# Attention block: the output's turn through ScalarE and GpSimd, masked maxima on VectorE, loads in parts

## The diff under test

The product with V, turned so that queries are on the partitions again, was a slot in VectorE's list of maxima (two reciprocals and two products, read from PSUM). It now has two places of its own: TensorE turns each half at another unit, ScalarE copies it to SBUF (`oq`), VectorE takes one reciprocal of both halves, and GpSimd multiplies. Diagonal pieces that stand alone in a slot (8 of the 19 slots of a quad) are no longer masked by four small matmuls; VectorE adds a tile of 0 and -1e30 and takes the maximum in one instruction per bank, and writes the sums back to PSUM. Diagonal pieces that share a slot are masked by matmuls as before. The semaphores of the two banks of a slot and of a unit become one. The slots are spread over the units by other weights. Loads of a quad in the loop go in four parts, each issued when the part before has landed. At the start SyncE issues the first load before the last stores, and the row sends before the second load; the load of the output weights moves to the end.

```diff
+LOAD_COLS = 430
+
 def spread():
-    out, done, cols = [], 0, [unit_cols(u)[1] for u in range(NU)]
+    out, done, cols = [], 0, []
     for u in range(NU):
-        at = [sum(cols[:u]) + cols[u] * (j + 1) / 2 for j in range(2)]
-        for a in at:
-            upto = round(NRED * a / sum(cols))
-            out.append(range(done, upto))
-            done = upto
+        w = unit_cols(u)[1]
+        pair = w if unit_pairs(u) == 2 else 2 * max(w, LOAD_COLS)
+        cols += [pair, QH * unit_cols((u - LAG) % NU)[1] + (pair if unit_pairs(u) == 2 else 0)]
+    for k in range(2 * NU):
+        upto = round(NMAX * sum(cols[:k + 1]) / sum(cols))
+        out.append(range(done, upto))
+        done = upto
     return out
...
+TURN_U = [6, NU]
+NORM_U = 2
+INV_R = 2
...
# QuadLoads
-    def load(self, sp, n, s, q, k):
+    def load(self, sp, n, s, q, k, base=None):
         for tile, t in ((k, 1), (q, 0)):
             for g in range(2):
...
+                if base is not None and (t, g) != (1, 0):
+                    sp.wait_ge(self.loaded[s], base + 16 * (len(TERMS) + 1) * (2 * (1 - t) + g))
+                    sp.sem_inc(self.part_seen, 1)
...
# project_stage, GpSimd
+                pool.memset(causal[:, :], 0.0).then_inc(causal_set, 1)
+                pool.wait_ge(causal_set, 1)
+                pool.affine_select(out=causal[:, :], in_=causal[:, :], compare_op=ALU.is_ge, fill=MASKED, base=CW - P,
+                                   pattern=[[-1, CW]], channel_multiplier=1).then_inc(causal_set, 1)
...
# attend_stage, SyncE
-                for k in range(2):
-                    turner.sync(sp, *turner.last_pair(k))
-                for s in range(1, BUFS):
-                    quad_in.load_rows(sp, qT[s], kT[s])
                 quad_in.load(sp, 1, 1, qT[1], kT[1])
-                for k in range(2, turner.UP):
+                for k in range(turner.UP):
                     turner.sync(sp, *turner.last_pair(k))
...
-                quad_in.load(sp, 2, 2, qT[2], kT[2])
-                turner.stored(sp, TILES)
-                sp.dma_start(wo_raw[:, :, :], w_out.rearrange("(t p) d -> p t d", p=P)).then_inc(wo_in, 16)
                 def step(n, s, i, left):
                     for c in sorted(range(2), key=lambda c: ROWS_U[c]):
                         if has_rows(left, c):
                             sp.wait_ge(exp_done, exp_number(n, left, ROWS_AT[c]) + 1)
                             send_rows((s + ROWS_Q[c]) % BUFS, c)
+                        if left == FIRST and c == 0:
+                            for k in range(1, BUFS):
+                                quad_in.load_rows(sp, qT[k], kT[k])
+                    if left == FIRST:
+                        quad_in.load(sp, 2, 2, qT[2], kT[2])
+                        turner.stored(sp, TILES)
+                    if left == 1:
+                        sp.dma_start(wo_raw[:, :, :], w_out.rearrange("(t p) d -> p t d", p=P)).then_inc(wo_in, 16)
                     if BUFS <= left < FIRST:
                         sp.wait_ge(exp_done, exp_number(n, left, EXP_AT[NU1 - 1, unit_pairs(NU1 - 1) - 1]) + 2)
-                        quad_in.load(sp, n + BUFS, s, qT[s], kT[s])
+                        quad_in.load(sp, n + BUFS, s, qT[s], kT[s], base=(i + 1) * LOADS)
...
# GpSimd, at unit NORM_U of the next quad
+                def normalise(at, before):
+                    pool.wait_ge(inv_done, before + 1)
...
+                    pool.tensor_tensor(dst, o[:, :, :, 0:HD], inv[:, :, :].unsqueeze(3).broadcast_to([P, 2 * 4, QH, HD]),
+                                       ALU.mult).then_inc(normed, 1)
...
# ScalarE, at the units TURN_U
+                def take_turned(n, left, c):
+                    act.wait_ge(turned, 2 * n + c + 3)
...
+                        act.wait_ge(normed, n + 1)
+                        act.activation(oq[:, c, :], ring[TURN_AT[c] % RING], ACT.Copy).then_inc(exp_done, 1)
...
# TensorE, maxima_slot
-                    if diag and not several:
-                        for j in range(2):
-                            for g in range(2):
-                                mm = mask(j, g, banks[g][:, w - P:w], P, False, j == 1)
-                                if j == 1:
-                                    mm.then_inc(red_out[g], 1)
+                    mm.then_inc(red_out, 1)
...
# VectorE, maxima
+                    v.wait_ge(red_out, slot + 1)
+                    one_diag = n == 1 and kc == qb // 4
...
                     for g in range(2):
-                        v.wait_ge(red_out[g], slot + 1)
                         src = banks[g][:, 0:n * w]
+                        if one_diag:
+                            v.tensor_tensor_reduce(src, src, causal[:, CW - w:CW], 1.0, MASKED, ALU.add, ALU.max,
+                                                   top[:, g, p, e:e + 1]).then_inc(red_done, 1)
+                            continue
...
-                def normalise(n, slot, banks):
-                    for c in range(2):
-                        v.wait_ge(red_out[c], slot + 1)
-                        o = banks[c].rearrange("p (b h x) -> p b h x", b=4, h=QH)
-                        v.reciprocal(inv[:, 4 * c:4 * c + 4, :], o[:, :, :, HD]).then_inc(inv_done, 1)
-                        v.wait_ge(inv_done, 2 * n + c + 1)
-                        dst = attn[:, bass.ds(n, 1), 4 * c:4 * c + 4, :].rearrange("p a b (h d) -> p (a b) h d", h=QH)
-                        v.tensor_tensor(dst, o[:, :, :, 0:HD], inv[:, 4 * c:4 * c + 4, :].unsqueeze(3).broadcast_to([P, 4, QH, HD]),
-                                        ALU.mult).then_inc(red_done, 1)
+                def invert(upto):
+                    v.wait_ge(exp_done, upto)
+                    o = oq[:, :, :].rearrange("p c (b h x) -> p (c b) h x", b=4, h=QH)
+                    v.reciprocal(inv[:, :, :], o[:, :, :, HD]).then_inc(inv_done, 1)
```

More of the change, by code:

```diff
@@ L99 @@
 HEAD = 4
-TURN_R, NRED = 18, NMAX + 1
 FIRST, LAST = QUADS, 0
 def slot_at(r):
-    i = HEAD + r - (r > TURN_R)
-    return 1 + i // NMAX, i % NMAX
+    return 1 + (HEAD + r) // NMAX, (HEAD + r) % NMAX
 def slot_of_end(end):
-    return next(r for r in range(NRED) if r != TURN_R and slot_at(r)[1] == end)
+    return next(r for r in range(NMAX) if slot_at(r)[1] == end)
 def has_slot(left, r):
-    return r == TURN_R or slot_at(r)[0] <= left or left == LAST and r in WO_SLOTS
+    return slot_at(r)[0] <= left or left == LAST and r in WO_SLOTS
 def has_unit(left, u):
     return left < FIRST if u < NU1 else left >= 1
+LOAD_COLS = 430
 def spread():
-    out, done, cols = [], 0, [unit_cols(u)[1] for u in range(NU)]
+    out, done, cols = [], 0, []
     for u in range(NU):
-        at = [sum(cols[:u]) + cols[u] * (j + 1) / 2 for j in range(2)]
-        for a in at:
-            upto = round(NRED * a / sum(cols))
-            out.append(range(done, upto))
-            done = upto
+        w = unit_cols(u)[1]
[5 more added lines that the diff above has]
+        done = upto
     return out
 SPREAD = spread()
-assert SPREAD[-1].stop == NRED
+assert SPREAD[-1].stop == NMAX
 def after_slot(r):
@@ L159, in places @@
 def places():
-    exp_at, rows_at, red_at, owner, n_exp = {}, {}, {}, {}, 0
+    exp_at, rows_at, turn_at, red_at, owner, n_exp = {}, {}, {}, {}, {}, 0
     at = 0
-    for u in range(NU):
+    for u in range(NU + 1):
+        if u in TURN_U:
+            turn_at[TURN_U.index(u)], owner[at] = at, ("exp", n_exp)
+            at, n_exp = at + 1, n_exp + 1
+        if u == NU:
+            break
         for c in range(2):
@@ L179, in places @@
                     at += 1
-    return exp_at, rows_at, red_at, owner, n_exp
-EXP_AT, ROWS_AT, RED_AT, OWNER, FULL_E = places()
+    return exp_at, rows_at, turn_at, red_at, owner, n_exp
+EXP_AT, ROWS_AT, TURN_AT, RED_AT, OWNER, FULL_E = places()
 PLACES = -(-len(OWNER) // RING) * RING
-FULL_X = FULL_E - 2
+FULL_X = FULL_E - 4
 def has_rows(left, c):
@@ L197, in has_place @@
         return has_slot(left, number // 2)
+    if at in TURN_AT.values():
+        return True
     if at in ROWS_AT.values():
@@ L221, in red_base @@
     if left == LAST:
-        return HEAD + (QUADS - 1) * NRED + count(1, "red") // 2
-    return (n + 1) * NRED + HEAD
+        return HEAD + (QUADS - 1) * NMAX + count(1, "red") // 2
+    return (n + 1) * NMAX + HEAD
 def unit_base(n, left):
@@ L234, in pairs_before @@
     return sum(unit_pairs(x) for x in range(u) if has_unit(left, x))
-assert count(BUFS, "exp") == FULL_E == count(2, "exp") and count(2, "red") == 2 * NRED
+assert count(BUFS, "exp") == FULL_E == count(2, "exp") and count(2, "red") == 2 * NMAX
 assert all(has_place(FIRST, at) for at in range(PLACES - 2 * RING, PLACES) if at in OWNER)
@@ L431, in project_stage @@
         rs = sb("rs", [P, 3], F32)
+        causal_set = sem("causal_set")
         consts = sem("consts")
@@ L812, in attend_stage @@
         v_copied = sem("v_copied")
-        red_out = [sem(f"red_out{g}") for g in range(2)]
+        red_out = sem("red_out")
```

(101 more changed lines are left out.)

31 lines of the change are left out of this document (18 added, 13 removed).

## What the kernel has to compute

```python
xn = layernorm(x)                                   # x: [2, 1024, 512]
q, k, v = split(clip(xn @ w_qkv.T, -8, 8))          # 32 heads of 16
q, k = layer_norm(q, q_w, q_b), layer_norm(k, k_w, k_b)
scores = einsum("bqhd,bkhd->bhqk", q, k) * 16 ** -0.5
scores = where(rel <= 0, scores + slopes * rel, -inf)   # rel = key position - query position
s = einsum("bhqk,bkhd->bqhd", softmax(scores), v).reshape(2, 1024, 512) @ w_out.T
g = silu(xn @ W.T + bias + lora(xn))
out = x + s * g
```

## Where the time went without the edit

| what | value |
|---|---|
| median of 3 runs | 814.87 us (812.85 to 819.18) |
| profiled execution, its own time | 814.7 us |
| span in the trace | 812.9 us |
| TensorE matmul, busy | 744.3 us, 92% |
| VectorE, busy | 571.2 us, 70% |
| ScalarE, busy | 435.0 us, 54% |
| GpSimd, busy | 153.3 us, 19% |
| DMA queue of the hardware | 43.2% of 16 engines' span |

### Profiler output for the unedited kernel

How to read it: one execution, slowest core, us unless ns; L and a number is a source line. 1 busy time by engine, 2 the same in 40 slices (tenths; PEclk the granted TensorE clock), 3 DMA queues, 4 the chain that set the end, 5 groups by cost and what they waited for, 6 DMA issues and landing times. The chain is left out here.

```text
span 812.9 us, 16730 instructions
## 1 busy us (share of the span) xinstructions
PE 744.3 (92%) x5263; PEld 452.4 (56%) x5263; DVE 571.2 (70%) x1085; ACT 435.0 (54%) x906; POOL 153.3 (19%) x247
## 2 busy tenths in 40 slices
PE   3899999999965099999999999999999999998898
PEld 3688888888852054444444445444444444443686
DVE  1566666666546178988988888898898898871575
ACT  3214233243240066776776676676677677778332
POOL 4002121121140022122122112112212211211220
PEclk8799999999995589999999999999999999999999
DMA  9402332331937901673474275366357337000344
GB/s 288 178 26 91 104 124 91 109 116 65 181 117 107 196 2 30 73 95 53 52 98 61 38 98 72 46 79 87 46 64 98 49 51 100 2 2 1 104 155 155
DMA packets 44738, 71.24 MB, mean 88 GB/s; under 512 B 10372, under 2 KB 27988, under 8 KB 44652
## 3 DMA queue, kind: packets, MB, share of 16 engines
q1 hardware_dynamic: 44636, 67.60, 43.2%
q0 software_dynamic: 64, 3.15, 0.9%
HBM read 47.46 MB, written 24.12 MB: 88 GB/s over the span
## 5 line engine op out<-in xcount | busy, mean ns | idle before, releaser
L1176 DVE TENSOR_REDUCE top<-psum 128x1 f32<-128x512 f32 (+3 forms) x608 | 360.5, 655 | 73.5 <-PE psum L1024 55.4
L969 ACT ACTIVATE prob<-psum 128x512 f32<-128x512 f32 (+1 forms) x512 | 258.1, 578 | 136.2 <-PE psum L1059 135.5
L1038 PE MATMUL psum<-kT,qT 60*128 60x512 f32 (+3 forms) x768 | 176.9, 414 | 17.1 <-issue 10.7
L1059 PE MATMUL psum<-qT,kT 63*128 63x512 f32 (+3 forms) x768 | 162.6, 415 | 21.1 <-DMA qT<-mrow 18.3
L1076 PE MATMUL psum<-prob,vq 128*32 128x512 f32 (+3 forms) x1536 | 163.7, 498 | 3.7 <-POOL prob L919 1.3
L919 POOL TENSOR_SCALAR_AFFINE_SELECT prob<-prob 128x512 f32<-128x512 f32 x128 | 81.2, 635 | 414.5 <-ACT prob L969 237.8
L1059 PEld LDWEIGHTS psum<-qT,kT 63*128 63x128 f32 x768 | 77.3, 185 | 145.0 <-ACT prob L969 73.4
L1038 PEld LDWEIGHTS psum<-kT,qT 60*128 60x128 f32 x768 | 92.6, 193 | 69.6 <-DVE top L1176 31.2
L1024 PE MATMUL psum<-mask_k,mask_q 64*128 64x128 bf16 (+1 forms) x704 | 79.3, 273 | 1.2 <-PEq L488 1.2
L334 POOL TENSOR_TENSOR part<-full,part 128x512 fp32r<-128x512 f32 x32 | 41.3, 1290 | 192.0 <-ACT part L330 191.8
L647 PE MATMUL psum<-wt_hi,xT_hi 128*128 128x512 f32 x256 | 73.1, 407 | 1.2 <-DVE wt_lo L730 1.2
(11 more groups left out here) (92 smaller groups left out, 576.3 us busy)
## 6 DMA issues: line engine op xcount, KB each, us to landing
kT<-k_scratch SPq DMA_DIRECT2D x96, 128.0 KB
qT<-q_scratch SPq DMA_DIRECT2D x96, 128.0 KB
q_scratch<-part SPq DMA_DIRECT2D x32, 256.0 KB, 2.2
k_scratch<-part SPq DMA_DIRECT2D x32, 256.0 KB, 2.2
xt<-_attn_hidden_states_dram SPq DMA_DIRECT2D x16, 256.0 KB, 2.8
xc<-_attn_hidden_states_dram SPq DMA_DIRECT2D x16, 256.0 KB, 2.8
out_dram<-y SPq DMA_DIRECT2D x16, 256.0 KB, 2.0
kT<-alibi_scratch SPq DMA_DIRECT2D x32, 96.0 KB
```

Of the source, the lines that this page charges most:

```text
L969: act.activation(prob[u % NPROB][:, 2 * j + g, 0:w], src[:, 0:w], ACT.Exp).then_inc(exp_done, 1)
L1038: mm = pe.matmul(banks[g][:, x * w:(x + 1) * w], qT[s][rows, p, qb * P:(qb + 1) * P], kT[s][rows, p, kc * CW:kc * CW + w], start=not sever ...
L1059: mm = pe.matmul(ring[(at + g) % RING][:, k * w:(k + 1) * w], kT[s][rows, p, kb * P:(kb + 1) * P], qT[s][rows, p, q0:q0 + w], start=True, ...
L1176: v.tensor_reduce(dst, src, AX.X, ALU.max).then_inc(red_done, 1)
```

## Expected

The prediction took TensorE as the fullest engine in the steady stretch (98%), with a wait at the start of attention; 815 - 12 (start) - 14 (16 quads) = 789 us, range 768 to 809.

## On the chip

New time over old: 1.115, so slower.

The kernel after takes 910.82 us (median of 4 runs, 906.76 to 914.01) against 817.02 us for the kernel before beside it: a ratio of 1.115, with a 95% interval of 1.108 to 1.122. The profiled execution took 914.01 us, its span is 911.2 us.

A forecast was written before the change was run, and what follows sets the result against it.

The forecast's parts named there:

- The step that failed: Loads of a quad in the loop: issuing them in four parts should cost nothing while SyncE isn't late.
- a saving of 1.1 us a quad: VectorE per quad: loses two reciprocals and two products of 0.425 us, keeps one reciprocal, about 1.1 us less.
- The start: Start of attention: row sends issued before the third buffer's loads win 12 of the 18 us TensorE waits.
- The gain per quad: Steady stretch, quad read as 28.5 us: fewer mask matmuls and less VectorE work give 14 to 16 us over 16 quads.
- TensorE's term: Steady stretch: 32 mask matmuls of 128 columns fewer per quad, counted 2.9 us but overlapping others, taken as 1 us.
- the rival by which it takes two passes: VectorE's add-and-maximum costs 0.65 us more on each of 16 per quad: about 865 us; slower by over 1% given 0.12.
- The rival that bunched slots cost: Follow-up experiments' rival, no chance given: new weights bunch slots in pairs behind the product with V, so banks come free late.

## Looking back

### Why the prediction was wrong

789 us were forecast, 768 to 809, with faster as the likeliest; the kernel got 94 us slower.

**The main cause: the rows of the maxima reach TensorE too late, for two reasons that the change brought with it, and TensorE's clock falls behind most of the waits.** One reason is the place. A quad's probabilities are made in 12 units, of which units 0 to 7 read the rows of the second half of the queries. The unit at which these rows are turned is computed from the spread of the slots of the maxima; it moved from unit 9 to unit 11, while sending and landing take 3.8 us and the rows are read at unit 0 of the next quad. It was enough for the move that the output's turn left the list of slots: with the old weights 19 slots instead of 20 give unit 11 too. Moving only this in the kernel before made it 66.8 us slower (882.46 against 815.67 us), with a wait of 2.86 us in each quad. The other is the load in four parts: SyncE stands between the parts and sends the first half's rows 9.1 us after they are ready. This alone made the kernel before 29.9 us slower (846.6 against 816.7 us). The sum, 96.7 us, is near the 93.8 us that the whole change lost, but by chance: taken out of the kernel after, one behind the other, the parts gave back 21.8 us (910.82 to 889.07) and the late place, with the rows at unit 10, some 44 us (to 844.8). In the loop a quad went from 35.7 to 33.8 us and, undisturbed, to 30.4; with the old weights and unit 9 to 28.8, below the 29.25 us of an undisturbed quad before. So there is a third cost, the new order of the slots, told below.

**The step that failed** is the sentence that loading in four parts should cost nothing while SyncE isn't late; alone it cost 29.9 us. It made the condition and didn't test it: a part is issued about 5.5 us after the one before (505.30, 510.76, 516.50, 521.80 us for their first DMAs), so the load holds SyncE for some 18 us of a quad, and the row sends come behind it in SyncE's order. The kernel before issued the same load in 7.4 us without a wait (496.23 to 503.6 us).

**What the prediction left out** weighs more: it took the order of the steady stretch as given and summed busy times of engines, while the change replaced the table from which the order follows. It counted the output's turn, taken out of VectorE's list, as a saving of 1.1 us a quad; with it the place of the rows moved. A count of the places before and after (unit 9, unit 11) would have shown it, at 66.8 us. The rows were 5.7 us ahead of their reader in the kernel before; with 3.8 us for the transport that left 2 us to give away.

**The clock.** The steady stretch was taken at full clock throughout. In the kernel after, the granted clock was 1.00 while TensorE stood from 504 to 506 us and 0.50 from 507 to 510 us; so it went behind 19 of its 26 waits for rows, among them all 16 for the second half's. With only the place of the rows moved, 15 waits of 2.86 us explain 43 of the 67 us by which the loop grew; for the rest, TensorE was busy 455.6 us instead of 430.0 with the same matmuls, at a mean granted clock of 0.89 for 1.00. The Trainium skill, "TensorE: Matmul & The Clock Gate", section "HAM oscillation — how this bites in real kernels", describes such a loop, in which a wait for data in every round sets the clock back so that each round begins slowly; this trace agrees, with quads of 34 to 39 us where the kernel before took 29.3, though the waits of the page's example are longer than the 2.36 us that were followed by half clock here.

**The start was right.** Of the 18 us wait at the start 12 were counted as won, and the first matmul of the probabilities began 11.7 us earlier (272.79 against 284.52 us).

**The gain per quad was of the right sign and half the size.** 14 to 16 us were expected from 16 quads, about 0.9 each. With loads whole, the old weights and the rows at unit 9, that is with the turn, the masked maxima, the joint semaphores and the start kept, an undisturbed quad took 28.8 against 29.25 us: 0.45 us. (The forecast read a quad as 28.5 us, 370 us over 13; the stretch holds 12.65 quads of 29.25 us. The sum doesn't change by it.) TensorE's term was right: it was busy 27.7 us in such a quad, 28.9 us before. But it now waits about 0.45 us in each for VectorE's columns ahead of the turn of the rows, and VectorE wasn't relieved by 1.1 us per quad: it was busy 24.86 us in an undisturbed quad of that run and 24.92 us in one of before. The masked maxima took up most of what the moved product freed. One of 512 columns follows the other after 0.65 us, and its read of the accumulator, 0.14 us, overlaps the next; four in a row with the last read hold VectorE for 2.70 us (496.35 to 499.05 us in the kernel after), four plain ones for 2.48 us. So the rival by which it takes two passes, with 865 us, was not what made the kernel slower.

**The rival that bunched slots cost is partly true.** The new weights bunch the slots in pairs. Going back to the old weights with whole loads, and leaving the rows late, took 32 us off (889.07 to 856.95), 1.6 us per quad (33.8 to 32.2). With the rows in time it was 1.6 us per quad again (30.4 to 28.8, the rows turned at unit 10 and then at unit 9). Over 15 quads that is 24 of the 98 us by which the loop grew. It isn't a shorter wait for the rows, which was 43.6 us in all with the old weights and 39.6 with the new. TensorE's busy time in the 15 quads fell from 460.6 to 439.3 us at nearly the same mean clock (0.90 and 0.89); which stands in the bunched order make this up isn't separated.

**What stays open.** With whole loads, the old weights and the rows at unit 9 the kernel still took 835.85 us, 2.2% above before. In its trace three turns of the loop take 10 to 13 us longer than other quads, some 35 us together, with stands of 5.72 and 4.00 us at the first, and instruction packets on queue 8 at that time. Without them its span of 840.3 us would be about 806, against 812.9 us before; this is an estimate, and so the 7 us that the other parts of the change would then be worth were not measured. The end, 7 us longer in the kernel after, holds one more late row (3.22 us), a new wait of 1.29 us for the output weights, whose load was moved there, and a stand of 3.44 us instead of 1.94 ahead of the output product: 6 us together.

### What to carry to other kernels

When a change alters a table from which places in a pipeline are computed, print the places before and after and give every value that crosses engines its distance: when it is ready, how long its transport takes, when it is read. A queue that carries both bulk loads and small urgent sends mustn't wait for the bulk: a wait put between two parts delays everything behind it in program order. And on an engine that fills the whole loop, price a new stand at more than its length; here 2.86 us of waiting cost 4.5 us per quad (67 us over 15).

### What the runs showed of the hardware

- TensorE stood 2.36 us for a row, and the granted clock went from 1.00 to 0.50 after it had begun to work again, for some 3.5 us. With only the rows' place moved this followed each of the 15 waits of the loop (2.77 to 3.13 us); with only the load in parts, 5 of 13 (1.35 to 2.33 us).
- Four sends of 4 KB each took 2.6 us to issue and 3.8 us from the first issue until the waiting matmul began.
- The masked maximum shows as two instructions, 0.723 us for 512 columns and 0.140 us to read the accumulator, which overlap the next one: 0.65 us from start to start, and 2.70 us for four in a row, against 2.48 us for four plain maxima.
- At the first turn of the loop the instruction queue carried 3 packets in two experiments, beside a load of 2 MB, and TensorE stood there 5.72 and 4.00 us in one and 4.80 us in the other; in the kernel before the queue carried none there, and there was no such stand.
